# A two-layer attention and expert kernel: quotient by token, key sums by row strips, heads by multiply-adds, three copies in eight on VectorE

## What was changed

Three of every eight copies of transposed probabilities go from ScalarE to VectorE (`BY_DVE`). The taking of each head's rows is four multiply-adds in place of a product and a reduction. The logarithm of the routing stands ahead of the hidden layers' bias additions on ScalarE, and the ranks are formed from the softplus in place of its root, so that only the last step waits for the root. In linear attention the numerator has tokens on the partitions, the denominator one column for each head; the quotient is taken there and transposed back. In the second half the key-value sums use strips of 32 rows in place of a widened value matrix. The value bias enters through a product with the output weights. The last gate is computed once for both halves. All four turn lists are new; the letter F is gone from TensorE's.

```diff
 TURNS = {
     "PE": (
-        "L P2 L P L10 P L P4 L P L8 P L2 a L2 P L3 a L2 a3 L P L P7 L P2 L a L6 a L a2 L a b P3 b F P2 b P b "
-        "P2 a P a2 P a3 P F2 b F8 a2 b F3 b S b T b T S2 T3 S V b T b T2 b T2 b3 T2 S V T b T V b T2 S T2 V "
-        "T2 S T2 V T2 S T2 V T2 S T2 V T S T2 c T V T2 S T2 c V T2 S T2 V T c T S c T2 V T2 c T S V T2 c S T2 "
-        "c T V T c T2 c T2 S V T c T2 V T2 c V c d G c d G4 c G d G d2 G3 d3 c d c d G3 d c G8 d G2 d2 G3 d4 "
-        "G5 d G3 d2 G5 d G5 d19 "),
+        "L2 P L10 P L P5 L P L8 P L2 a L2 P L3 a L2 a3 L P L P7 L P L a L6 a L a2 L P a b P2 a3 b a3 b P b P "
+        "a P a P2 S P4 T S b P S T2 b T b T2 S V T b T b T2 S b T2 b V T b S T b3 T2 V T2 V S T b T2 b T S T2 "
+        "V T2 V S T4 V T2 c T2 S V T2 S T2 V T2 c T2 S V T4 c S V T2 c T2 c S V T2 c S T2 c T2 c T2 c S V c V "
+        "T2 c T2 V T2 c V c d3 c G8 d c d4 G d G3 d G2 d c d c G6 c G d G2 d6 G4 d G2 d2 G5 d G4 d19 "),
...
     "ACT": (
-        "L P2 L P3 L P3 a P L8 P L P a4 P a3 P2 L P5 L7 a L a4 L a3 P b P b2 P b3 P b P a b3 S b2 S T b2 T b "
-        "S3 T2 S T S3 T S2 T2 S T2 S4 T2 S T b T S2 T2 S T2 S2 T2 S2 T2 S T2 S2 T2 S2 T2 S2 T2 S T S2 T2 S T "
-        "S2 T2 S2 T2 S2 T2 S2 T2 S T c T S4 T2 S T2 S T S c4 S T2 S2 T2 S T S2 T S T2 S2 T2 S2 T2 S T S T2 c6 "
-        "d c d4 c2 d13 "),
+        "L2 P3 L P4 a P L8 P L P a4 P a3 P2 L P5 L7 a L a5 L a3 P b3 P b a b2 P b P S P S P S T S6 T b T S2 b "
+        "T b2 S b2 T S b2 T b T2 S4 T S4 T S2 T S T b T S2 T S T S3 T S2 T2 S2 T2 S2 T S2 T2 S3 T S T S2 T S2 "
+        "T2 S2 T c S2 T S2 T c4 S2 T2 S3 T S T S3 T S2 T2 S T2 c6 d c d c d13 "),
...
-        BY_DVE = ()
+        BY_DVE = (1, 4, 7)
...
                 act.wait_ge(sig("abs_ready"), h + 1)
                 s.activation(fr[2], fr[1], ACT.Exp, scale=-1.0).then_inc(sig("e_ready"), 1)
                 yield
+                act.wait_ge(sig("w_ready"), h + 1)
+                s.activation(fr[4], fr[3], ACT.Ln).then_inc(sig("ln_ready"), 1)
+                yield
                 hidden(4, B[0:H0, HTOK:], 1)
                 yield
                 for n in range(4):
                     hidden(n, A[:, HTOK * (n % 2):HTOK * (n % 2 + 1)], 2 + n // 2)
                     yield
-                act.wait_ge(sig("w_ready"), h + 1)
-                s.activation(fr[4], fr[3], ACT.Ln).then_inc(sig("ln_ready"), 1)
                 act.wait_ge(sig("hid_ready"), 5 * h + 5)
...
                 yield
                 act.wait_ge(sig("vtok_ps"), h + 1)
-                if not h:
+                if h:
+                    s.copy(vb[:, 0:HTOK], B[:, 0:HTOK]).then_inc(sig("vtok_ready"), 1)
+                    yield
+                else:
                     act.wait_ge(sig("vb_ready"), 1)
-                for b in range(4):
-                    at = 512 + P * b
-                    s.activation(vb[:, at:at + P], vtok(h, 1), ACT.Identity, scale=wt("batchof")[:, b:b + 1])\
-                        .then_inc(sig("vb2_ready"), 1)
-                    yield
+                    for b in range(4):
+                        at = 512 + P * b
+                        s.activation(vb[:, at:at + P], vtok(1), ACT.Identity, scale=wt("batchof")[:, b:b + 1])\
+                            .then_inc(sig("vb2_ready"), 1)
+                        yield
...
-                act.wait_ge(sig("gate_arg"), h + 1)
-                e = slice(RE * h, RE * (h + 1))
-                s.activation(mr[2][:, e], mr[1][:, e], ACT.Exp).then_inc(sig("gate_exp"), 1)
-                yield
 
             def experts():
                 yield from linear_stages(1)
+                act.wait_ge(sig("gate_arg"), 2)
+                s.activation(mr[2], mr[1], ACT.Exp).then_inc(sig("gate_exp"), 1)
+                yield
                 act.wait_ge(sig("buf_ps"), 2)
                 s.copy(bufT[:, HS:SLOTS], bank[3][:, 0:HS]).then_inc(sig("buf_b_ready"), 1)
...
-                dve.wait_ge(sig("act_ready"), h + 1)
+                dve.wait_ge(sig("softplus_ready"), h + 1)
 
                 pair = [P, HT, E0, E0]
                 f4 = [a.rearrange("p (t e j) -> p t e j", t=HT, e=E0) for a in (fc0, fc1)]
-                a_j, a_e = e3(av).unsqueeze(2).broadcast_to(pair), e3(av).unsqueeze(3).broadcast_to(pair)
-                ch.add(v.tensor_tensor(f4[0], a_j, a_e, ALU.is_gt))
-                ch.add(v.tensor_tensor(f4[1], a_j, a_e, ALU.is_equal))
+                s_j, s_e = e3(sp).unsqueeze(2).broadcast_to(pair), e3(sp).unsqueeze(3).broadcast_to(pair)
+                ch.add(v.tensor_tensor(f4[0], s_j, s_e, ALU.is_gt))
+                ch.add(v.tensor_tensor(f4[1], s_j, s_e, ALU.is_equal))
                 yield
                 ch.join()
                 before = wt("before").unsqueeze(1).broadcast_to([P, HT, E0 * E0])
...
                 ch.add(v.tensor_reduce(t1, fc0.rearrange("p (k j) -> p k j", j=E0), AX_X, ALU.add))
                 yield
                 ch.join()
+                dve.wait_ge(sig("act_ready"), h + 1)
                 v.scalar_tensor_tensor(cf, t1, 1.5, av, ALU.is_lt, ALU.mult).then_inc(sig("cf_ready"), 1)
...
             def take_heads():
 
+                own = wt("own4")
                 for n in range(BATCH // 4):
                     dve.wait_ge(sig("o1_ready"), 4 * n + 4)
                     o = bank[OB1][:, :].rearrange("p (b j q) -> p b j q", b=4, j=4)
-                    t = otmp.rearrange("p (b j q) -> p b j q", b=4, j=4)
-                    own_b = wt("own4").unsqueeze(1).unsqueeze(3).broadcast_to([P, 4, 4, SEQ])
-                    if n:
-                        dve.wait_ge(sig("oT_ready"), n)
-                    v.tensor_tensor(t, o, own_b, ALU.mult).then_inc(sig("o1_taken"), 1)
-                    yield
-                    dve.wait_ge(sig("o1_taken"), n + 1)
-                    v.tensor_reduce(oT[:, P * n:P * (n + 1)].rearrange("p (b q) -> p b q", b=4),
-                                    t.rearrange("p b j q -> p b q j"), AX_X, ALU.add).then_inc(sig("oT_ready"), 1)
-                    yield
+                    to = oT[:, P * n:P * (n + 1)].rearrange("p (b q) -> p b q", b=4)
+                    for j in range(4):
+                        if j:
+                            dve.wait_ge(sig("oT_part"), 3 * n + j)
+                            ins = v.scalar_tensor_tensor(to, o[:, :, j, :], own[:, j:j + 1], to, ALU.mult, ALU.add)
+                        else:
+                            ins = v.tensor_scalar(to, o[:, :, 0, :], own[:, 0:1], None, ALU.mult)
+                        ins.then_inc(sig("oT_ready" if j == 3 else "oT_part"), 1)
+                        yield
 
             def linear_stages(h):
...
                 dve.wait_ge(sig("oT_ready"), 2 * h + 2)
-                ch.add(v.tensor_tensor(oT[:, c], oT[:, c], A[:, 0:HTOK], ALU.mult))
-                yield
-                ch.join()
-                v.tensor_scalar(oT[:, c], oT[:, c], wt("bv1"), None, ALU.add).then_inc(sig("o1T_ready"), 1)
+                v.tensor_tensor(oT[:, c], oT[:, c], A[:, 0:HTOK], ALU.mult).then_inc(sig("o1T_ready"), 1)
                 yield
                 dve.wait_ge(sig(f"xo{h}_ps"), 4)
                 dve.wait_ge(sig(f"xb{h}_ready"), 2)
...
-                                vtok(h, 0).unsqueeze(1).broadcast_to([P, 4, P]),
-                                wt("batchof").unsqueeze(2).broadcast_to([P, 4, P]), ALU.mult).then_inc(sig("vb_ready"), 1)
-                yield
+                if not h:
+                    v.tensor_tensor(vb[:, 0:512].rearrange("p (b d) -> p b d", b=4),
+                                    vtok(0).unsqueeze(1).broadcast_to([P, 4, P]),
+                                    wt("batchof").unsqueeze(2).broadcast_to([P, 4, P]), ALU.mult).then_inc(sig("vb_ready"), 1)
+                    yield
...
                 v.tensor_tensor(bs(qk), bs(qp), ksum.unsqueeze(2).broadcast_to([P, HB, SEQ]), ALU.mult).then_inc(sig("qksum_ready"), 1)
                 yield
                 same4 = wt("samehead").unsqueeze(1).broadcast_to([P, 4, D])
-                for t in range(HT):
-                    dve.wait_ge(sig("kvs_ps"), HT * h + t + 1)
-                    if h and t == 0:
+                for r in range(4) if h else ():
+                    dve.wait_ge(sig("kvs_strips"), r + 1)
+                    if r == 0:
                         dve.wait_ge(sig("ffo_ps"), 1)
+                    v.tensor_tensor(kvs.rearrange("p (t b d) -> p t b d", t=HT, b=4)[:, :, r, :],
+                                    bank[KVB[r]][:, 0:HTOK].rearrange("p (t d) -> p t d", t=HT),
+                                    wt("samehead").unsqueeze(1).broadcast_to([P, HT, D]), ALU.mult).then_inc(sig("kvs_ready"), 1)
+                    yield
+                for t in range(0 if h else HT):
+                    dve.wait_ge(sig("kvs_ps"), t + 1)
                     v.tensor_tensor(kvs[:, 512 * t:512 * (t + 1)].rearrange("p (b d) -> p b d", b=4),
```

(133 more changed lines are left out.)

1 line of the change is left out of this document (removed), and 9 rows, old and new, of the table TURNS.

## The computation

```python
x = x + local_cross_attention(norm(x), ctx)      # 16 heads of 8, 512 keys per sequence, windows of 16 keys
x = x + rwkv(norm(x))                            # recurrent scan over the 32 tokens
# shared and routed experts: 8 experts, two of them by score
logits = X @ routing_W.T + expert_bias
activation = sqrt(softplus(logits)); combine = top-2 values of activation, else 0
x = x + silu(X @ sW1 + sb1) @ sW2 + sb2 + sum_e combine_e * expert_e(X)
# full cross attention with mask: 16 heads of 8, 512 keys per sequence
weights = softmax(q k^T * scale - 1e15 * mask);  out = weights @ v + bv;  x = x + out @ Wo + bo
# linear attention
qp, kp = relu(q) + 0.001, relu(k) + 0.001
kvs = kp^T v (by sequence and head); num = qp kvs; den = qp . sum(kp)
att = num / den;  add1 = att @ wo + x;  x = x + gelu(gelu(norm(add1) @ w1 + b1) @ w2 + b2) + add1
# 16 experts, the best one, 32 slots each
x = x + gate * expert_best(norm(x))
```

## Baseline

| | |
|---|---|
| time, median of 2 runs | 259.18 us (259.06 to 259.3) |
| profiled execution | 259.0 us, span 256.9 us |
| TensorE busy | 234.4 us (91%) |
| VectorE busy | 171.0 us (67%) |
| ScalarE busy | 145.5 us (57%) |
| GpSimd busy | 28.0 us (11%) |

### Profiler output for the unedited kernel

How to read it: one execution, slowest core, us unless ns; L and a number is a source line. 1 busy time by engine, 2 the same in 40 slices (tenths; PEclk the granted TensorE clock), 3 DMA queues, 4 the chain that set the end, 5 groups by cost and what they waited for, 6 DMA issues and landing times.

```text
span 256.9 us, 5308 instructions
## 1 busy us (share of the span) xinstructions
PE 234.4 (91%) x2008; PEld 165.3 (64%) x2008; DVE 171.0 (67%) x491; ACT 145.5 (57%) x318; POOL 28.0 (11%) x47
## 2 busy tenths in 40 slices
PE   7899999999997999855999999999999969898996
PEld 6332795575965789423587665667586656888585
DVE  2174825999747996565547857996848858824672
ACT  2303561273657700299898999999997453162030
POOL 3010001010205102504002200010000111201000
PEclk9999999999999958997799999999999999999999
DMA  7999929300000000600007000000006999000001
GB/s 213 425 438 406 429 56 217 65 0 0 4 0 0 3 1 23 140 3 0 0 3 166 1 4 3 0 3 0 4 4 245 408 411 422 30 0 1 3 3 41
DMA packets 2904, 26.79 MB, mean 104 GB/s; under 512 B 448, under 2 KB 704, under 8 KB 1344
## 3 DMA queue, kind: packets, MB, share of 16 engines
q1 hardware_dynamic: 2880, 26.47, 28.5%
HBM read 26.20 MB, written 0.26 MB: 103 GB/s over the span
## 4 chain that ended last, share of the span: by engine, by line
PE 53%; DVE 17%; ACT 14%; issue 10%; DMA 2%; POOL 2%; SPq 0%; POOLq 0%; DVEq 0%; ACTq 0%
PE bank L1271 6%; PE bank L1395 6%; PE bank L1249 5%; ACT ctx_sb L557 4%; PE bank L1214 3%; PE bank L1381 3%; DVE ctx_sb L943 3%; ACT work_sb L568 3%; PE bank L1411 2%; DMA ctx_sb<-ctx 2%; PE bank L1354 2%; PE bank L1210 2%; PE bank L1337 2%; PE bank L1587 2%; PE bank L1578 1%
## 5 line engine op out<-in xcount | busy, mean ns | idle before, releaser
L943 DVE CUSTOM_DVE_ANT_0 ctx_sb<-bank,mask_sb 128x512 f32<-128x512 f32 x64 | 41.3, 686 | 14.3 <-PE bank L1381 12.1
L557 ACT ACTIVATE ctx_sb<-ctx_sb,small_sb 128x512 f32<-128x512 f32 x64 | 46.5, 737 | 3.4 <-DVE small_sb L943 3.4
L1395 PE MATMUL bank<-early_sb,ctx_sb 128*128 128x128 f32 x256 | 38.9, 287 | 3.7 <-ACT ctx_sb L557 2.7
L1395 PEld LDWEIGHTS bank<-early_sb,ctx_sb 128*128 128x128 f32 x256 | 28.7, 145 | 18.4 <-issue 11.2
L568 ACT COPY work_sb<-bank 128x512 f32<-128x512 f32 x64 | 35.3, 596 | 3.0 <-PE bank L1395 2.8
L378 POOL TENSOR_TENSOR rstd_sb<-veps_sb,minus_half_sb 128x2 f32<-128x2 f32 (+1 forms) x13 | 10.2, 783 | 158.8 <-DVE veps_sb L641 124.4
L1381 PE MATMUL bank<-k_sb,work_sb 32*128 32x512 f32 x128 | 19.2, 670 | 3.7 <-DVE small_sb L943 3.7
L476 ACT ACTIVATE k_sb<-bank,early_sb 128x512 f32<-128x512 f32 x12 | 8.2, 684 | 22.6 <-PE bank L1210 22.4
L1214 PEld LDWEIGHTS bank<-late_sb,ctx_sb 128*128 128x128 f32 x128 | 16.2, 200 | 4.6 <-issue 4.5
L1214 PE MATMUL bank<-late_sb,ctx_sb 128*128 128x128 f32 x128 | 17.5, 288 | 1.6 <-ACT k_sb L476 1.0
L704 DVE SCALAR_TENSOR_TENSOR work_sb<-bank,early_sb,work_sb 128x512 f32<-128x512 f32 x16 | 11.9, 747 | 9.4 <-PE bank L1249 8.9
(11 more groups left out here) (255 smaller groups left out, 400.3 us busy)
## 6 DMA issues: line engine op xcount, KB each, us to landing
k_sb<-moe_w SPq DMA_DIRECT2D x1, 4096.0 KB, 13.4
ctx_sb<-moe_w SPq DMA_DIRECT2D x1, 4096.0 KB, 17.1
ctx_sb<-ctx SPq DMA_DIRECT2D x3, 1024.0 KB, 15.5
late_sb<-late SPq DMA_DIRECT2D x1, 2895.0 KB, 21.5
mask_sb<-ctx_tok SPq DMA_DIRECT2D x1, 2048.0 KB, 14.0
v_sb<-ctx_tok SPq DMA_DIRECT2D x1, 2048.0 KB, 27.7
mask_sb<-mask SPq DMA_DIRECT2D x4, 512.0 KB, 8.9
mask_sb<-mask SPq DMA_DIRECT2D x8, 256.0 KB, 4.4
```

What stands on the lines that cost most here:

```text
L557: s.activation(sc[u % NSC], sc[u % NSC], ACT.Exp, bias=smin[:, u:u + 1], scale=-1.0, accum_out=rsum[:, u:u + 1]).then_inc(sig("p1_ready"), 1)
L943: v.tensor_tensor_reduce(sc[u % NSC], bank[SB[u % GROUPS]][:, :], mask[:, KEYS * b:KEYS * (b + 1)], MASK_BIG, 3e38, ALU.add, ALU.min, smin ...
L1395: last = nc.tensor.transpose(bank[TB[u % 2]][:, P * k:P * (k + 1)], sc[u % NSC][:, P * k:P * (k + 1)], wt("ident"))
```

## Expected

ScalarE was taken to bound attention, with TensorE and VectorE taking over almost at once after the change. From 259.2 us, 3 (copies), 3.5 (routing) and 2 (tail) were subtracted, giving 250.7 us, range 245 to 256.

## Timing with the edit

Faster: a run takes 4.4% less time than it did.

The changed kernel takes 248.36 us (median of 11 runs, 246.57 to 251.76), the kernel before in the same series 260.27 us (10 runs). The ratio is 0.9555, 95% interval 0.9511 to 0.9598; it compares fast runs alone (the others show a lower granted clock and a longer time), so it is not the quotient of the two medians. The profiled execution took 248.77 us, its span is 246.7 us, 10.2 us less than before.

The account below looks back on a forecast made before the run.

Parts of the forecast that it names:

- ScalarE sets the pace of attention: Attention, 143 to 180 us: ScalarE full, 37.0 of 37 us; once copies move, TensorE and VectorE (some 36 us) limit almost at once.
- The copies are worth 3 us: Whole attention: moving 24 probability copies from ScalarE to VectorE gains 3 us, not the 14 us that they cost.
- The routing is worth 3.5 us: Second half's routing, 108 to 130 us: earlier logarithm and ranks beside the root gain 3.5 us, one more table switch counted against.
- Some ten exponentials: Second half's routing: the new turns put some ten exponentials ahead of its logarithm, counted within the 3.5 us.
- The tail is worth 2 us: Second half's tail: one small reciprocal for two, value product of 1.95 us halved, bias addition off VectorE; gain 2 us.
- The fear that the low clock lasts longer without the filler: Ahead of attention: without filler multiplications clock 0.72 holds 20 us longer, costing 5.6 us; with late minima, near 260 us (within 2%: 0.17).
- One more table switch on ScalarE: Second half's routing: one added table load on ScalarE, 1.28 us, set against the routing's gain.

## Afterwards

### Why the prediction was right in its sum, and which of its steps missed

**The outcome.** The kernel became 4.45% faster (ratio 0.9555; medians 260.27 and 248.36 us, where 250.7 was forecast with a range of 245 to 256). The main cause is that attention starts earlier: the routing is shorter, and the new lists let nothing stand between its steps. From logits to coefficients it takes 6.1 and 6.9 us in the two halves in place of 14.5 and 16.5, and attention's first minimum starts at 95.0 in place of 108.5 us. Attention itself is not shorter (98.2 us from there to its last head output, 93.6 before), so 8.9 of these 13.5 us are left when it ends. Routing and lists are both needed: with the old routing in the new lists the kernel took 268.89 us, 1.0383 of the kernel before, and with the new routing in the old lists 1.0012 of it.

What the 24 copies on VectorE add is not shown. With them back on ScalarE the changed kernel took 257.69 us, and with other places in the list 1.0006 of the kernel before, but each of the two placings made waits of its own. Moved alone into the old lists the copies cost time (1.088 and 1.108 by two placings, 1.102 with the new routing), again with such waits.

The clock alone cannot be the cause. Its mean was 0.973 in the profiled execution before and 0.979 after, and the time withheld (the span times the missing share) differs by 1.8 us, an estimate of the most that it explains of the 10.2 us.

**ScalarE sets the pace of attention, and with the copies moved TensorE and VectorE become the limit: half right.** ScalarE was full before, 37.0 of 37 us from 143 to 180 us. With the change it is busy 31.7 us there, but the other two are not full either: TensorE 34.9 (36.2 before), VectorE 33.0 (29.2 before, some 36 forecast). Nor did the pace rise: the last 40 of the 64 minima start within 50.4 us in both kernels. ScalarE's share of the chain that ended last fell from 14 to 4%.

**The copies are worth 3 us: not borne out.** This term was read as a gain in the steady stretch of attention, and none came there. With the copies put back on ScalarE the span lost 9.2 us, and ScalarE was busy 59.67 of 62 us between 118 and 180 us where it is 55.14 with the change. But much of that loss is one wait that putting them back had made: ScalarE stood 5.58 us before a late transposition, the second half's routing had its logits at 115.9 in place of 111.8 us, and the second half's queries came 7.2 us later (144.7 in place of 137.5 us). With other places the routing was on time (coefficients at 119.4 us, 118.7 with the change) and ScalarE was busy only 49.15 of those 62 us, and still the gain was gone, with longer waits between copies and transpositions. The runs show neither 3 us nor another price.

**The routing is worth 3.5 us as a term of its own: missed.** The waits that it was to remove were read rightly: five bias additions and the root stood in the way, 5.58 and 3.02 us of idle time on VectorE when they are put back. Some ten exponentials were to move ahead of the second half's logarithm, and 11 stand there in place of 2. But the gain was looked for in the second half, between 108 and 130 us, where attention had started and TensorE waited. It came in the first half, whose coefficients lead by 10.6 us and let attention start 13.5 us earlier; the second half's coefficients lead by 4.8 us. Nor is it a term of its own. In the old lists the shorter routing gave no clear gain, since VectorE reached the logarithm, done at 72.64 us, only at 77.10 us; in the new lists, taking it away cost 19.0 us of the span, of which the clock explains at most 8.4 us (the same estimate, from means of 0.949 and 0.979). The Trainium skill's page "PSUM — Partial Sum Buffer", section "Engine vs sequencer instructions", says that the queues of ScalarE, VectorE and GpSimd are strictly first in, first out; the trace with the new routing in the old lists agrees, with 4.46 us between the end of the logarithm and its first use. The two terms add up to 6.5 us and the middle of the kernel, from the routing to the end of attention, gained 6.7 us: that is luck, as neither was gained where it was looked for.

**The head of the kernel: missed altogether.** The prediction had no term for it. In the old list two key projections, which wait for the first keys to arrive, stood ahead of the first transposition on TensorE; in the new one they stand behind it. With the old order of these put back alone, the routing's logits came 2.0 us, the first minimum 3.0 us and the last head output 2.2 us later. The kernel took 248.91 us, 0.9614 of the kernel before (0.9546 to 0.9683), which the changed kernel's interval overlaps; among runs with a mean clock of 0.986 it was 1.2 us slower.

**The tail is worth 2 us: right as far as the linear attention.** From the last head output to the sum in the linear attention the changed kernel needs 17.1 us in place of 19.4, 2.3 us less, with one reciprocal of 0.35 us for two, a product of 0.64 for 1.95 us (it was forecast to halve), and the bias that has left VectorE. Of this, 1.0 us is lost again before the end, where the clock is at 0.81. This was read from the traces; no run put the quotient, the bias or the gate back, so their shares are not shown.

**The fear that the low clock lasts longer without the filler: not borne out in the middle.** Between 118 and 130 us the granted clock is 1.00, where it was 0.72; in the 10 us ahead of it TensorE is busy 8.29 us with attention's own work, where it was 5.57. It did return in other runs: with the routing put back it was 0.66 from 70 to 95 us, while TensorE was busy 17.50 of 25 us.

**One more table switch on ScalarE: right for the second half's routing.** Exponentials now stand between the logarithm and the activations of the hidden layers, so the exponential's table is loaded twice after the logarithm, at 115.17 and 124.18 us, where it was loaded once. Over the whole kernel the loads fell from 11 to 10, as the tail has two in place of four. Timeline of ScalarE in the changed kernel:

```profile
112.68 0.58 ACT L568 COPY work_sb<-bank 128x512 f32<-128x512 f32 x1
113.28 1.28 ACT L539 ACT_TABLE_LOAD   x1
114.58 0.22 ACT L539 ACTIVATE small_sb<-small_sb 128x16 f32<-128x16 f32 x1
...
115.17 1.28 ACT L557 ACT_TABLE_LOAD   x1
```

The Trainium skill's page "ScalarE: Activation LUTs", section "What ACT_TABLE_LOAD costs", puts a switch at about 1283 ns of load and about 1380 ns of drain. The load agrees (1283 ns); of a drain the trace shows none, as the load starts 0.02 us after the copy and the next instruction 0.02 us after the load, and the measurement decides.

**What stays open.** What the copies on VectorE are worth, and how much of the gain the lists alone carry. No list was made anew for the old routing or for the old copies, so the runs say what the parts are worth in these lists and places, not what the best list for each would give.

### What to carry to other kernels

Where each engine's order is fixed, an operation that is made faster can be worth nothing until the lists put its user right behind it (1.0012 here), and lists that are fitted to fast steps can be worse than the old ones once a step is slow again (1.0383). So price such a change together with its list, along the path to the next stage's start, and not by the busy time that it takes off one engine. An experiment that moves an operation in such a list has to be read first for the waits that its new place makes: here they left no run that prices the copies. Read the first entries of a changed order too: two operations that wait for data, moved behind work that was ready, brought the steps up to the end of attention some 2 us forward.

### What was not expected of the hardware

TensorE's clock differs from run to run of one kernel, and the time follows it. In the changed kernel the mean granted clock was 0.986 in six runs of 246.57 to 248.36 us, 0.979 in three of 248.77 to 249.43 us, and 0.966 to 0.973 in three of 250.82 to 251.76 us. In the kernel before it was 0.947 to 0.980 in the runs that list it, with 263.41 us at 0.948 and 256.21 us at 0.980. At 0.979 and 0.980 (three runs and two) the kernels are 6.8 to 9.0 us apart, against 11.9 us in the medians: part of the gain in the medians goes with the clock, which was higher in more of the changed kernel's runs.

In the profiled run of the changed kernel a low stretch lies near the end. Clock and busy times there:

```profile
218.00:222.00 4.00, 3.30 (x23) 2.90 (x21) 1.88 (x8) 0.42 (x1) 0.71 (x1) 1.00 0.00 0
222.00:226.00 4.00, 3.70 (x23) 3.39 (x24) 1.72 (x9) 1.92 (x3) 0.00 (x0) 0.80 0.00 0
226.00:230.00 4.00, 3.72 (x20) 3.38 (x20) 1.99 (x8) 0.00 (x0) 0.00 (x0) 0.77 0.00 0
```

and with only the head of TensorE's list put back:

```profile
222.00:226.00 4.00, 2.99 (x21) 2.41 (x21) 1.77 (x8) 0.86 (x2) 0.71 (x1) 1.00 0.00 0
226.00:230.00 4.00, 3.41 (x29) 3.22 (x29) 2.78 (x14) 1.07 (x2) 0.00 (x0) 1.00 0.00 0
```

The steps there ran at the full clock (1.00), and the 2.2 us by which that kernel was behind shrank to 0.9 us at its end. By this comparison the stretch at a granted clock of 0.81, from 222 to 231 us, cost some 1.3 us, an estimate from the two traces; what brought it on in one run and not in the other was not tried.
